# Where a layer kernel turns its first blocks, computes its first weight addresses and adds its attention rows

## What was changed

In the first stage only the even blocks go through the two transfers. An odd block is written straight into `rows`, turned on TensorE by products with the identity, and copied into `xT` by ScalarE (both halves of the first four odd blocks, then the high half, with VectorE copying the low half). From block 11 on VectorE normalises one tile in four. The two shared splits move from the last two blocks to blocks 8 and 9, and a projection is read one step earlier. At the end of the second stage the first loads and addresses of experts on TensorE move from behind its last loop into the last eight units. In the third stage VectorE's attention additions move behind the gate and three steps later, the table of extras behind the second gate, the loads of extra tiles two steps later, and the block writes two jobs later.

```diff
--- before.py
+++ after.py
@@ -81,7 +81,11 @@
 PARTS = [(0, 2), (2, 5), (5, 10), (10, 16)]
 PART_OF = [k for k, (lo, hi) in enumerate(PARTS) for _ in range(lo, hi)]
 ROOT_AT = {1: 1, 2: 4, 3: 9}
-PROJ_LAG = 5
+PROJ_LAG = 4
+SENT = NB // 2
+LOW_BY_DVE = 4
+SPLIT_AT = 8
+DVE_TILES = 11
 CSUM_BLOCK = 8
 ATT = 4
 APAIRS = NT // 2
@@ -125,7 +129,7 @@
 for q, job in enumerate(JOBS):
     job.place = q
 FIRST_OF_TURN = [min(q for q in range(NJOB) if JOBS[q].turn == n) for n in range(STEPS)]
-WRITE_AT = [min(n for n in range(AHEAD, STEPS) if FIRST_OF_TURN[n - AHEAD + 1] >= TPB * (i + 1) // ADDS + 3) for i in range(NB)]
+WRITE_AT = [min(n for n in range(AHEAD, STEPS) if FIRST_OF_TURN[n - AHEAD + 1] >= TPB * (i + 1) // ADDS + 5) for i in range(NB)]
 LAST_EXTRA = max(job.place for job in JOBS if not job.main)
 LAST_OF_TURN = [max(q for q in range(NJOB) if JOBS[q].turn == n) for n in range(STEPS)]
@@ -428,6 +435,12 @@
         sorted_tiles = sorted_rows.rearrange("(t p) w -> t p w", p=P)
         out_rows = out.rearrange("b s c -> (b s) c")
+        def halves(i):
+
+            if i % 2:
+                return rows16[:, TPB * i:TPB * (i + 1), 0:2 * P].rearrange("p j (s c) -> p j s c", s=2)
+            return stage[:, i // 2 % 4]
+
         def rows_landed(eng, step):
             n = TURN_ORDER.index(step)
@@ -449,13 +462,12 @@
                 sp.dma_start(dst, src).then_inc(const_in, 16)
             for r in range(2):
                 sp.dma_start(second[:, :, r, :], wall[r, :, W2:WCOL].rearrange("p (h c) -> p h c", h=2)).then_inc(w2_ready, 16)
-            for i in range(NB):
-                r = i % 4
-                sp.wait_ge(rows_lo, i + 1)
-                sp.dma_start(xT[:, i].rearrange("p j s c -> p (j s) c"), stage[:, r].rearrange("p j s c -> p (j s c)"),
-                             transpose=True).then_inc(xt_in[r], 16)
-                sp.dma_start(rows[:, TPB * i:TPB * (i + 1), 0:CW], stage[:, r].rearrange("p j s c -> p j (s c)").bitcast(I32)
-                             ).then_inc(row_in[r], 16)
+            for k in range(SENT):
+                sp.wait_ge(rows_lo, 2 * k + 1)
+                sp.dma_start(xT[:, 2 * k].rearrange("p j s c -> p (j s) c"), stage[:, k % 4].rearrange("p j s c -> p (j s c)"),
+                             transpose=True).then_inc(xt_in[k % 4], 16)
+                sp.dma_start(rows[:, 2 * TPB * k:2 * TPB * k + TPB, 0:CW], stage[:, k % 4].rearrange("p j s c -> p j (s c)").bitcast(I32)
+                             ).then_inc(row_in[k % 4], 16)
             sp.wait_ge(scratch_free, 1)
             for e in range(NSH, NE):
                 sp.dma_start(second[:, :, e, :], wall[e, :, W2:WCOL].rearrange("p (h c) -> p h c", h=2)).then_inc(w2_ready, 16)
@@ -520,9 +532,30 @@
         @block.tensor
         def _(pe):
+            def turn(g, r):
+                i = 4 * g + r
+                if i % 2 == 0:
+                    return
+                k = i // 2
+                pe.wait_ge(rows_lo, i + 1)
+                if k >= 2:
+                    pe.wait_ge(xt_ready, k - 1)
+                if k - 2 >= LOW_BY_DVE:
+                    pe.wait_ge(xt_low, k - 1 - LOW_BY_DVE)
+                for bank, off in ((pA, 0), (pB, P)):
+                    for j in range(TPB):
+                        mm = pe.matmul(bank[:, k % 2, j * P:(j + 1) * P], rows16[:, TPB * i + j, off:off + P],
+                                       c["ident"][:], start=True, stop=True)
+                mm.then_inc(turned, 1)
+
             def project(g, r):
                 i = 4 * g + r
-                pe.wait_ge(xt_in[r], 16 * (g + 1))
+                if i % 2:
+                    pe.wait_ge(xt_ready, i // 2 + 1)
+                    if i // 2 >= LOW_BY_DVE:
+                        pe.wait_ge(xt_low, i // 2 + 1 - LOW_BY_DVE)
+                else:
+                    pe.wait_ge(xt_in[i // 2 % 4], 16 * (i // 8 + 1))
                 if past(i, 2):
                     pe.wait_ge(proj_read, i - 1)
                 for j in range(TPB):
@@ -536,7 +569,7 @@
                     pe.matmul(pY[:, 1, 0:P], c["ones32"][:], wo[:], start=True, stop=True).then_inc(csum_done, 1)
             pe.wait_ge(small_split, 1)
-            pipeline(pe, NB, 4, 4, [(0, project)])
+            pipeline(pe, NB, 4, 4, [(0, turn), (2, project)])
             def routing_products(g, u):
@@ -620,7 +653,7 @@
             rounds(pe, 2, ATT, shared[:1] + shared[1:])
             pe.wait_ge(table_ready, 1)
             straight(ROUND * ATT, ROUND * (ATT + 1), both)
-            rounds(pe, ATT + 1, UNITS // ROUND, both)
+            rounds(pe, ATT + 1, UNITS // ROUND - 1, both)
             FIRST, SECOND = 2, 4
             FIRST_LEAD = SECOND - FIRST + 1
             loaded = []
@@ -655,7 +688,7 @@
             def ready_expert(t, k):
                 if t < TILES:
-                    if k == 0:
+                    if k == 0 and t:
                         load_experts(t)
                     pe.lower_val(expert(t, k) * WCOL)
@@ -670,6 +703,19 @@
                 if t < TILES:
                     pe.lower_ap(second_weight(t, k, h))
+            def first_addresses(g, u):
+
+                if u == 0:
+                    load_experts(0)
+                elif u < 4:
+                    for k in range(2):
+                        ready_expert(u - 1, k)
+                else:
+                    col, h = ((W1, 0), (W1, 1), (W3, 0), (W3, 1))[u - 4]
+                    for k in range(2):
+                        ready_first(0, k, col + h * P)
+
+            straight(UNITS - ROUND, UNITS, both + [(0, first_addresses, UNITS - ROUND, UNITS)])
             def spread_sides():
                 pe.wait_ge(spread_ready, 1)
@@ -753,14 +799,6 @@
                         ready_expert(job.t + FIRST_LEAD, k)
                 mm.then_inc(d_l2, 1)
-            load_experts(0)
-            for t in range(FIRST_LEAD):
-                for k in range(2):
-                    pe.lower_val(expert(t, k) * WCOL)
-            for col in (W1, W3):
-                for k in range(2):
-                    for h in range(2):
-                        ready_first(0, k, col + h * P)
             straight(UNITS, UNITS + 3, both)
             pipeline(pe, NJOB, UNROLL, NJOB // UNROLL, [(0, r_turn), (SECOND, r_second), (FIRST, r_first)])
@@ -790,13 +828,23 @@
                 act.wait_ge(scaled, PART_OF[i] + 1)
                 if i >= 4:
                     act.wait_ge(rows_lo, i - 3)
-                for j in range(TPB):
+                for j in range(TPB if i < DVE_TILES else TPB - 1):
                     t = TPB * i + j
                     a = nc.scalar.activation(xs[:, r, j, :], base[:, t, :], ACT.Identity, bias=st[:, 1, t:t + 1],
                                              scale=st[:, 7, t:t + 1])
                 a.then_inc(xs_ready, 1)
+            def turned_copy(g, r):
+                i = 4 * g + r
+                if i % 2 == 0:
+                    return
+                k = i // 2
+                act.wait_ge(turned, k + 1)
+                for s, bank in enumerate((pA, pB) if k < LOW_BY_DVE else (pA,)):
+                    a = nc.scalar.copy(xT[:, i, :, s, :], bank[:, k % 2, :].rearrange("p (j c) -> p j c", j=TPB))
+                a.then_inc(xt_ready, 1)
+
             def later_roots(g, r):
                 for k, step in ROOT_AT.items():
                     if 4 * g + r == step:
@@ -807,10 +855,10 @@
                 if i == CSUM_BLOCK:
                     act.wait_ge(const_in, 16 * n_const)
                     nc.scalar.copy(bo[:], bo_raw[:]).then_inc(wp_hi, 1)
-                if i >= NB - NSH:
-                    split_high(0, i - (NB - NSH))
-
-            pipeline(act, NB, 4, 4, [(0, normalise), (1, shared_high), (0, later_roots)])
+                if SPLIT_AT <= i < SPLIT_AT + NSH:
+                    split_high(0, i - SPLIT_AT)
+
+            pipeline(act, NB, 4, 4, [(0, normalise), (0, shared_high), (2, turned_copy), (0, later_roots)])
             def exponentials(g, u):
@@ -829,7 +877,9 @@
                     nc.scalar.activation(weight, weight, ACT.Exp).then_inc(logit_exp, 1)
                 if n == ROWS_UNIT:
                     for r in range(4):
-                        act.wait_ge(xt_in[r], 16 * (NB // 4))
+                        act.wait_ge(xt_in[r], 16 * (SENT // 4))
+                    act.wait_ge(xt_ready, NB - SENT)
+                    act.wait_ge(xt_low, NB - SENT - LOW_BY_DVE)
                     nc.scalar.copy(first_x[:].rearrange("p (b s) -> p b s", s=2), xT[:, 0:NB:2, 0, :, 0]).then_inc(first_done, 1)
                     act.wait_ge(first_done, 1)
                     for k in range(2 * BATCH):
@@ -924,9 +974,10 @@
                 i = 4 * g + r
                 pool.wait_ge(rows_hi, i + 1)
                 pool.sem_inc(pool_go, 1)
-                nc.gpsimd.tensor_tensor(stage[:, r, :, 1, :], xs[:, r, :, :], stage[:, r, :, 0, :], ALU.subtract).then_inc(rows_lo, 1)
-
```

(53 more changed lines are left out.)

## The program it belongs to

```python
xn = _layernorm(x)
# attention
off = xn @ W_off + b_off
w   = softmax(xn @ W_attn + b_attn)            # over 4 points in each of 8 heads
g   = take_along_axis(xn[:, 0, :], clip(int(off[..., 0])), axis=1)
s   = sum(g * w, axis=(heads, points))
a   = broadcast_to(s[..., None], xn.shape) @ W_out + b_out
# experts
ffn = lambda x, w1, w2, w3: silu(x @ w1.T) * (x @ w3.T) @ w2.T
rw, sel = top_k(xn @ router_w.T + expert_bias, 2);  rw = softmax(rw)
f = sum over the 2 chosen experts of rw * ffn(xn, expert) + sum over the 2 shared of ffn(xn, shared)
out = x + a + f
```

## Baseline

| what | before |
|---|---|
| time, median of 3 runs | 441.27 us (440.79 to 441.97) |
| the profiled execution's own time / its span | 441.97 us / 439.9 us |
| PE, PEld busy | 85%, 72% of the span |
| DVE, ACT, POOL busy | 76%, 41%, 43% |
| mean granted clock of TensorE | 0.977 of full speed |

### Profiler output for the unedited kernel

How to read it: one execution, slowest core, us unless ns; L and a number is a source line. 1 busy time by engine, 2 the same in 40 slices (tenths; PEclk the granted TensorE clock), 3 DMA queues, 4 the chain that set the end, 5 groups by cost and what they waited for, 6 DMA issues and landing times.

```text
span 439.9 us, 12355 instructions
## 1 busy us (share of the span) xinstructions
PE 372.4 (85%) x4229; PEld 316.7 (72%) x4229; DVE 336.5 (76%) x915; ACT 178.2 (41%) x411; POOL 190.4 (43%) x153
## 2 busy tenths in 40 slices
PE   0144595888699999999998899999999999999990
PEld 0044443555467777777777799999999999999990
DVE  5886589898956789999997788876666667666670
ACT  3577326118422256666666334442222222222220
POOL 0454300346777643333310000000788888886763
PEclk9999999789999999999999899999999999999997
DMA  8999910001162759767766134566465565653331
GB/s 302 294 242 193 219 26 1 1 19 41 32 168 84 142 87 147 147 146 143 145 115 109 47 92 121 147 128 147 59 74 63 64 74 64 74 65 33 32 31 18
DMA packets 111538, 45.49 MB, mean 103 GB/s; under 512 B 82176, under 2 KB 105088, under 8 KB 111488
## 3 DMA queue, kind: packets, MB, share of 16 engines
q1 hardware_dynamic: 99792, 36.01, 39.3%
q0 software_dynamic: 11264, 8.69, 14.0%
q10 hardware_dynamic: 432, 0.11, 0.1%
HBM read 10.94 MB, written 12.88 MB: 54 GB/s over the span
## 4 chain that ended last, share of the span: by engine, by line
PE 71%; DVE 14%; ACT 4%; issue 3%; DMA 3%; SPq 2%; POOL 1%; DVEq 0%; POOLq 0%; ACTq 0%
PE pY L749 16%; PE pY L595 10%; PE pAB L723 8%; PE pAB L721 8%; PE pAB L722 8%; PE pAB L580 6%; PE pAB L581 5%; PE pAB L582 5%; PE pV L607 3%; ACT units L795 2%; DVE hot L997 2%; DVE hbuf L1083 1%; SPq L455 1%; DMA rows<-hot 1%; DVE wsp L1142 1%
## 5 line engine op out<-in xcount | busy, mean ns | idle before, releaser
L964 POOL DMA_INDIRECT out_dram<-xT,rows x64 | 99.0, 1548 | 111.1 <-DMA out_dram<-base 85.6
L953 POOL DMA_INDIRECT sorted_rows<-rows,slot x64 | 68.5, 1070 | 74.0 <-DVE hbuf L1083 50.6
L910 ACT ACTIVATE units<-pAB 128x512 f32<-128x512 f32 x78 | 46.4, 594 | 123.7 <-PE pAB L723 120.3
L722 PE MATMUL pAB<-rows,wsp 128*128 128x128 f16 x512 | 90.2, 221 | 0.0
L723 PE MATMUL pAB<-rows,wsp 128*128 128x128 f16 x512 | 90.2, 221 | 0.0
L721 PE MATMUL pAB<-rows,wsp 128*128 128x128 f16 x512 | 90.2, 221 | 0.0
L749 PE MATMUL pY<-wsp,hbuf 128*128 (+1 forms) x620 | 87.2, 284 | 2.2 <-DVE hbuf L1344 1.9
L851 ACT ACTIVATE units<-pAB 128x512 f32<-128x512 f32 x64 | 38.1, 597 | 99.7 <-PE pAB L582 99.7
L749 PEld LDWEIGHTS pY<-wsp,hbuf 128*128 128x128 f32 x620 | 76.1, 193 | 3.1 <-issue 2.9
L1344 DVE SCALAR_TENSOR_TENSOR hbuf<-pAB,units 128x512 f32<-128x512 f32 x78 | 53.6, 687 | 31.9 <-PE pAB L723 31.3
L595 PE MATMUL pY<-wsp,hbuf 128*128 128x128 f32 x512 | 70.8, 283 | 0.0
(11 more groups left out here) (150 smaller groups left out, 573.5 us busy)
## 6 DMA issues: line engine op xcount, KB each, us to landing
base<-in_x SPq DMA_DIRECT2D x8, 512.0 KB, 7.1
rows<-hot SPq DMA_DIRECT2D x16, 256.0 KB, 3.1
out_dram<-base SPq DMA_DIRECT2D x16, 256.0 KB, 2.6
wraw<-in_wall SPq DMA_DIRECT2D x10, 256.0 KB, 2.8
proj<-sorted_rows SPq DMA_DIRECT2D x27, 68.5 KB, 1.9
wsp<-in_wall SPq DMA_DIRECT2D x10, 128.0 KB
sorted_rows<-rows,slot POOLq DMA_INDIRECT x64, 2.4
out_dram<-xT,rows POOLq DMA_INDIRECT x64, 3.4
```

The source lines that it names most:

```text
L722: pe.matmul(o, hi, x(1), start=False, stop=False)
L953: pool.indirect_dma_start(sorted_rows, bass.IndirectOffsetOnAxis(ap=slot[:, t:t + 1].bitcast(U32), axis=0), rows[:, t, :], None, bounds_ch ...
L964: pool.indirect_dma_start(out_rows, bass.IndirectOffsetOnAxis(ap=meta[:, t, DEST - CW:DEST - CW + 1].bitcast(U32), axis=0), yt[:, t], None ...
```

## Forecast, written ahead of the run

The prediction took three stages in sequence, with savings in the first and at the hand-over to the third reaching the end: 441.3 - 3.5 (first stage) - 4.3 (hand-over), about 433.5 us, range 428.5 to 438.5 us.

## Timing with the edit

The edit saved 1.5% of the run time.

The changed kernel takes 434.37 us (median of 8 runs, 432.53 to 435.69) against 441.2 us before (8 runs, 439.24 to 442.46): a ratio of 0.9846, 95% interval 0.982 to 0.9873, so 6.8 us less (5.6 to 7.9). The profiled execution took 433.53 us over a span of 431.7 us; the one of before took 441.97 us over 439.9 us.

The account below looks back on a forecast made before the run.

Parts of the forecast that it names:

- The addresses: Hand-over to the third stage: TensorE's 1.61 us wait for addresses shrinks, 1.2 us saved, as reading the table still takes some.
- The gate and the clock: Hand-over, before the first gate: 2.4 us from additions, 0.7 us from the table of extras and a clock that dips less.
- the nine additions: VectorE's additions of 2.44 us ahead of the third stage's first gate; moving them was counted as 2.4 us saved.
- 0.7 us for the rest: At the hand-over: 0.7 us saved by the table of extras and a clock that dips less.
- The first stage: End of the first stage: halving the transfers takes their queue away, leaving about 3.5 us saved.
- the queue of transfers: End of the first stage: halving the transfers removes this queue of about 10 us and frees VectorE of its waits on it.
- ScalarE becomes the limit: First stage without the transfer queue: ScalarE limits, with 5.1 us more work, about half inside its idle 5.5 us before L795.
- a queue of 10 us: End of the first stage: the transfer queue of about 10 us, from which the first stage's saving was worked out.
- half of ScalarE's 5 us: First stage: of ScalarE's 5.1 us more work (7.1 - 2.0), about half falls in idle time; half was set against the queue.
- 5 us of latency: End of the first stage: some 5 us for the last block through GpSimd, TensorE, copy and projection, taken off the saving.
- The late sends: Third stage: block writes and first send come two jobs later, but sends catch up with TensorE before the end; counted as nothing.
- The way to slower: Whole kernel: ScalarE's copies on the chain, addresses costing as much, late sends adding 3 us or more; about 444 us, chance 0.06.

## Afterwards

### Why the prediction was right, and which term was mis-sized

The prediction was 433.5 us, by three terms: 3.5 us from the first stage, 1.2 us from addresses, and 3.1 us from the gate (the multiplication on VectorE whose result TensorE's second products wait for) and the clock behind it. The kernel took 434.37 us, 6.8 us less than before.

The main cause is the hand-over between the second and the third stage, where TensorE stopped standing still. It had waited 1.61 us for its sequencer to compute addresses and 1.86 us for the first gate on VectorE. The other part is the first stage, whose end no longer waits for transfers. Each part was made alone: the moved addresses are worth 1.9 us (0.8 to 3.0), VectorE's order in the third stage 2.8 us (1.8 to 3.8) and the first stage 1.6 us (0.6 to 2.6). Together that is 6.3 us of 6.8 us, 4.7 us of it at the hand-over, so within these intervals the parts add up. That the forecast came within 0.9 us is in part luck: it had the first stage 1.9 us too high and the gate 0.3 us too high, and the addresses 0.7 us too low.

- **The addresses were forecast at 1.2 us and gave 1.9 us.** The forecast kept some of the cost, for reading the table among the last units. The interval does not exclude 1.2 us, but the trace after shows none of that cost: TensorE's products run without an idle moment from 230 to 256 us, and the shared units end 1.8 us earlier after their last gate. The sequencer's work fits behind products already queued.
- **The gate and the clock were forecast at 3.1 us and gave 2.8 us.** The forecast took the nine additions at their full 2.44 us and 0.7 us for the rest. That split was wrong though its sum was near: only 1.86 us of TensorE's idle time was there to be had, and with the additions alone put back TensorE waits 0.86 us. The remainder, 0.9 us in the medians, fits the clock. Before, it fell to its lower level behind that wait, and the step from the first job to the second took 4.2 us instead of 2.2 us. In another execution with the same 1.86 us of wait it did not fall, so in the median this would be worth less than the 1.9 us that the two traces show.
- **The first stage was forecast at 3.5 us and gave 1.6 us (0.6 to 2.6): the mis-sized term.** That the queue of transfers would go was right; the last block had landed at 55.8 us and no transfer is in the chain now. The step that failed is "ScalarE becomes the limit". That held up to 41.3 us only: ScalarE's last tiles were done by 46.2 us and it then idled 1.85 and 3.58 us ahead of its copies. What came to limit the end of the stage is VectorE, which took over tiles and copies and whose own two splits of the shared weights were moved ahead of its last blocks. These splits stand in the chain and took 0.97 and 1.60 us there; put back to the last blocks they take 0.68 us each, and the last low half then starts 1.45 us earlier. The working was off as well: a queue of 10 us, less half of ScalarE's 5 us, less 5 us of latency, is 2.5 us and not the 3.5 us that went into the sum. 2.5 us is what the two traces show at the last projection and lies inside the measured interval.
- **The late sends cost nothing, as forecast, but only just.** GpSimd's first send came 3.3 us earlier while TensorE ran 8.2 us ahead, so it sent without a gap until 414.65 us, where before it had caught up at 397.78 us; the last send was at 423.42 us.
- **The way to slower did not come about.** It took three things: ScalarE's copies all on the chain of waits, addresses that cost as much among the last units, and sends that come late enough to hold the end; the trace after shows none of them.

What stays open is the exact worth of the first stage, because TensorE's clock varies there between executions. Three traces with the same code in this stage have their last projection read at 54.29, 54.56 and 55.45 us, with a granted clock of 1.00, 0.70 and 0.50 from 51 to 55 us. With the first stage changed alone, its trace loses another 1.1 us to the lower clock near 90 us and wins 1.4 us at the hand-over, where the clock did not fall; and with the addresses moved alone, which changes nothing before 200 us, the trace is 1.2 us ahead of before by 97.30 us, with a clock of 1.00 from 86 to 93 us against 0.76. The order of TensorE's work there matters little: projecting ahead of turning left the time as it was (ratio 0.983 against 0.9846). Whether the late splits make the kernel faster still is also not settled (432.73 us, with an interval that overlaps).

### What to carry to other kernels

Look at hand-overs between long stages: a few microseconds of bookkeeping on one engine that stand between its last piece of one stage and the first of the next cost their full idle time, and sometimes slow products behind it too; put such work among instructions that are already queued, or behind the first result that another engine waits for. When a queue is taken off the critical path, work out the next limit for every engine with its order and its neighbours, not only for the one that got the most new work. Before two traces are compared in a stretch of TensorE's products, compare the granted clock there: the same products took 3.03 us at the end of this first stage in a trace with a clock of 0.70, and 3.92 us in one with 0.50. And when the main engine gets ahead, look how much slack the engine that drains its results has left: here the sends had caught up 34 us before the last of them, and after the change only 9 us before it.

### What the runs showed of the hardware

An instruction of VectorE that starts while GpSimd is at work can last until GpSimd is done. The timeline of the changed kernel shows it twice:

```profile
39.12 1.15 POOL L978 TENSOR_TENSOR hot<-units,hot 128x512 f16<-128x512 f32 x1 [3.15 <-DVE hot L1116]
39.23 1.13 DVE L1111 TENSOR_SCALAR units<-base,hot 128x128 f32<-128x128 f32 x1
...
43.57 1.15 POOL L978 TENSOR_TENSOR hot<-units,hot 128x512 f16<-128x512 f32 x1 [1.45 <-DVE hot L1116]
43.67 1.60 DVE L1041 SCALAR_TENSOR_TENSOR wsp<-wraw,wsp 128x512 f16<-128x512 f32 x1
```

The kernel with the splits put back to the last blocks runs the same instruction in 0.68 us, beside a small copy of GpSimd that starts 0.01 us ahead of it; there it is the copy that takes longer (0.84 us, against 0.30 us in the changed kernel). Its timeline:

```profile
49.93 0.84 POOL L982 COPY rows<-c_dest 128x64 int32<-128x64 int32 x1
49.94 0.68 DVE L1041 SCALAR_TENSOR_TENSOR wsp<-wraw,wsp 128x512 f16<-128x512 f32 x1
```

The tile of 128x128 takes 0.33 us at 45.19 us and 1.13 us beside GpSimd; the split takes 0.68 us or 1.60 us. So the first tile given to VectorE, for which ScalarE needs about 0.4 us, cost VectorE nearly three times that. The Trainium skill, page "SBUF — State Buffer", section "SBUF: two separate sides", says that the two engines share a pair of ports under an exclusive lock: of a GpSimd instruction and a VectorE instruction that needs the shared pair, the one that starts first holds it for the whole instruction, and the other is blocked. These rows agree in that VectorE's instruction does not end before GpSimd's; the tile ends only 0.09 us behind it and the split 0.55 us, less than the 0.33 and 0.68 us that they take otherwise, as if part of that time ran during the wait. The copy beside the split goes the other way round; its lead of 0.01 us is too small to tell which of the two came first.

The clock of TensorE did not fall in every execution with the same wait: with 1.86 us of idle time before the first second product it fell in two traces (before, and with the addresses alone) and stayed up in a third (with the first stage alone). With 0.86 us of it, one trace, it stayed up. The times follow the clock: of the 22 runs of the kernel before that were made beside the first experiments, the six with a mean granted clock of 0.984 to 0.986 took 439.1 to 440.6 us, and the eight with 0.977 or 0.978 took 441.0 to 442.3 us; where in the kernel it fell in each of them is not recorded.

A granted clock of 1.00 early in a profile is not always full speed. In the kernel before, the windows read 1.00 from 57 to 64 us, while products of 128x512 start every 0.43 us up to 61.5 us and every 0.215 us from 62 us on. With the splits put back the window from 51 to 55 us reads 1.00 too, while the last turn takes 1.03 us, as it does at a clock of 0.50 with the first stage alone.
